# A graph block on one core: x's first four tiles are scaled and rounded on ScalarE, clipped on VectorE

**Profiler page.** How to read it: one execution, slowest core, us unless ns; L and a number is a source line. 1 busy time by engine, 2 the same in 40 slices (tenths; PEclk the granted TensorE clock), 3 DMA queues, 4 the chain that set the end, 5 groups by cost and what they waited for, 6 DMA issues and landing times.

```text
span 482.1 us, 6405 instructions
## 1 busy us (share of the span) xinstructions
PE 472.7 (98%) x2117; PEld 378.2 (78%) x2123; DVE 348.7 (72%) x497; ACT 246.8 (51%) x389; POOL 85.6 (18%) x155
## 2 busy tenths in 40 slices
PE   6899999999999999999999999999999999999997
PEld 2466667888888888888888888888888888888886
DVE  6998887557777966665767765439988858857685
ACT  4797787786698555532231231116685333354430
POOL 4545520131520320000000000002500200403400
PEclk9999999999999999999999999999999999999999
DMA  8996568999999455556555666737994796999984
GB/s 284 345 303 257 193 206 255 338 375 243 332 291 329 139 205 182 175 200 206 202 177 181 204 208 196 232 131 199 190 245 127 177 263 238 221 268 215 284 185 162
DMA packets 45832, 110.41 MB, mean 229 GB/s; under 512 B 4208, under 2 KB 6512, under 8 KB 45808
## 3 DMA queue, kind: packets, MB, share of 16 engines
q1 hardware_dynamic: 38992, 97.40, 60.5%
q0 software_dynamic: 6528, 12.58, 14.8%
q10 hardware_dynamic: 288, 0.13, 0.1%
HBM read 105.91 MB, written 4.19 MB: 228 GB/s over the span
## 4 chain that ended last, share of the span: by engine, by line
PE 95%; DVE 2%; DMA 1%; issue 0%; SPq 0%; ACT 0%; DVEq 0%
PE bank L1405 60%; PE bank L1508 31%; PE bank L1363 3%; DMA wgt<-in_weight 1%; PE bank L1352 1%; PE bank L1376 1%; DVE bn L803 1%; SPq L318 0%; DVE x_sb L1334 0%; DVE xq L830 0%; DVE y L822 0%; DVE wgt L999 0%; DVE wst L962 0%; DVE wgt_q L1010 0%; DVE wgt L1007 0%
## 5 line engine op out<-in xcount | busy, mean ns | idle before, releaser
L1405 PE MATMUL bank<-moving,w_hi 128*128 (+1 forms) x762 | 256.6, 391 | 0.1
L1405 PE MATMUL bank<-moving,w_lo 128*128 128x512 f32 (+1 forms) x506 | 197.1, 389 | 0.0
L1405 PEld LDWEIGHTS bank<-moving,w_hi 128*128 128x128 f32 x762 | 143.0, 188 | 30.6 <-issue 0.4
L870 DVE TENSOR_TENSOR w_lo<-stage_t,w_hi 128x640 fp32r<-128x640 f32 (+2 forms) x78 | 78.4, 1005 | 80.2 <-ACT w_hi L606 80.2
L606 ACT ACTIVATE w_hi<-stage_t 128x640 fp32r<-128x640 f32 (+2 forms) x78 | 68.6, 880 | 121.6 <-PE bank L1405 113.9
L1405 PEld LDWEIGHTS bank<-moving,w_lo 128*128 128x128 f32 x506 | 95.0, 188 | 19.4
L1508 PE MATMUL bank<-w_hi,moving 128*128 128x512 f32 x300 | 92.4, 389 | 0.0
L1508 PEld LDWEIGHTS bank<-w_hi,moving 128*128 128x128 f32 x300 | 56.2, 188 | 11.8 <-DVE w_lo L944 0.2
L1508 PE MATMUL bank<-w_lo,moving 128*128 128x512 f32 x150 | 58.4, 389 | 0.0
L1508 PE MATMUL bank<-third_hi,moving 128*128 128x512 f32 x144 | 44.4, 389 | 0.0
L504 POOL DMA_DIRECT2D stage_a<-in_adj_t x8 | 10.7, 1343 | 177.5 <-DMA stage_a<-in_adj_t 153.6
(11 more groups left out here) (134 smaller groups left out, 456.8 us busy)
## 6 DMA issues: line engine op xcount, KB each, us to landing
stage_t<-in_adj_t SPq DMA_DIRECT2D x38, 512.0 KB, 3.8
stage_a<-in_adj SPq DMA_DIRECT2D x30, 512.0 KB, 4.9
stage_a<-in_adj_t SPq DMA_DIRECT2D x28, 512.0 KB, 5.4
stage_t<-in_adj_t SPq DMA_DIRECT2D x32, 320.0 KB, 5.6
stage_a<-in_adj SPq DMA_DIRECT2D x16, 448.0 KB, 6.3
stage_t<-in_adj_t SPq DMA_DIRECT2D x16, 384.0 KB, 5.2
stage_a<-in_adj SPq DMA_DIRECT2D x16, 384.0 KB, 5.4
stage_t<-in_adj_t POOLq DMA_DIRECT2D x12, 512.0 KB, 11.1
```

Of the source, the lines that this page charges most:

```text
L870: nc.vector.tensor_tensor(lo[:, first:cols], from_transpose(c, n, j)[:, first:cols], hi[:, first:cols].bitcast(F32), ALU.subtract).then_in ...
L1405: mm = nc.tensor.matmul(bank[:, t % BANKS, :], w[:, i * P:(i + 1) * P], mov, start=(first and m == 0), stop=(last and m == len(passes) - 1))
```

**Timings so far.**

| what | value |
|---|---|
| time, median of 3 runs | 484.24 us (483.73 to 484.25) |
| the profiled execution's own time, and its span | 484.05 us, 482.1 us |
| granted TensorE clock, mean | 1.0 of full speed |
| busy: TensorE / VectorE / ScalarE | 472.7 / 348.7 / 246.8 us |
| share of TensorE in the chain that ended last | 95% |
| TensorE busy from 30 to 60 us | 29.77 us |
| VectorE and ScalarE busy from 14 to 18 us | 3.73 and 2.83 us of 4 |
| ReLU of x's tile 1 on ScalarE | from 14.03 us, 0.80 us |
| rounding of x's tile 1 on VectorE | from 15.77 us, 0.43 us |
| ScalarE idle before the support's ReLU of tile 0 | 0.57 us, ends at 15.40 us |

**Reference program.**

```python
h = jnp.maximum(_layernorm(x), 0.0)                  # 2048 x 512
# act_alpha, bit = 4:
x_q = jnp.round(jnp.minimum(h / alpha, 1.0) * 15) / 15 * alpha
support = relu(matmul(x_q / act_delta, weight_q / wgt_delta) * act_delta * wgt_delta)
support_q = act_quant(support)                       # again 15 levels
x = x + adj @ support_q                              # 2048 x 2048 by 2048 x 512
h = jnp.maximum(_layernorm(x), 0.0)
x = x + second_layer(h, adj)                         # a normalised, symmetric adj
```

**Patch.** ScalarE gets a second pass over each of x's tiles 0 to 3, directly behind the ReLU: `y0 * cst[0] + MAGIC`, in place. VectorE's two passes over such a tile (`clip_x`: multiply, minimum; `round_x`: add MAGIC, subtract MAGIC) become one: minimum with MAGIC + 15, subtract MAGIC. Tiles 4 to 15 stay as they were.

```diff
--- before.py
+++ after.py
@@ -559,6 +559,13 @@
                 nc.scalar.activation(y0[:, j % 2, :], x_sb[:, t, :], ACT.Relu, scale=rstd0[:, j:j + 1],
                                      bias=bias0[:, j:j + 1]).then_inc(y_ready, 1)
 
+            def scale_x(j):
+
+                act.wait_ge(cst_done, 2)
+                act.wait_ge(y_ready, j + 1)
+                nc.scalar.activation(y0[:, j % 2, :], y0[:, j % 2, :], ACT.Copy, scale=cst[:, 0:1],
+                                     bias=MAGIC).then_inc(y_clipped, 1)
+
             def copy_turned(n, j):
                 t = 4 * n + j
                 act.wait_ge(turned_ready, t + 1)
@@ -681,19 +688,23 @@
                 nc.scalar.activation(wgt[:, part, :], wgt[:, part, :], ACT.Identity,
                                      bias=wmv[:, 2:3]).then_inc(wgt_centred_act, 1)
             normalise_x(0, 0)
+            scale_x(0)
             split_hi(0, 0, 0)
             act.wait_ge(wgt_clipped, 1)
             nc.scalar.activation(wgt_q[:, :HALF, :], wgt[:, :HALF, :], ACT.Copy, bias=-MAGIC).then_inc(wgt_done_act, 1)
             copy_turned(0, 0)
             normalise_x(0, 1)
+            scale_x(1)
             act.wait_ge(cst_done, 5)
             relu_support(0, 0)
             copy_turned(0, 1)
             normalise_x(0, 2)
+            scale_x(2)
             split_hi(0, 0, 1)
             relu_support(0, 1)
             copy_turned(0, 2)
             normalise_x(0, 3)
+            scale_x(3)
             split_hi(0, 0, 2)
             relu_support(0, 2)
             normalise_x(1, 0)
@@ -830,6 +841,13 @@
                 nc.vector.tensor_scalar(xq[:, j % 2, :], y0[:, j % 2, :], MAGIC, MAGIC, ALU.add,
                                         ALU.subtract).then_inc(xq_ready, 1)
 
+            def clip_rounded_x(j):
+                if j >= 2:
+                    dve.wait_ge(turned_ready, j - 1)
+                dve.wait_ge(y_clipped, j + 1)
+                nc.vector.tensor_scalar(xq[:, j % 2, :], y0[:, j % 2, :], MAGIC + ACT_LEVELS, MAGIC, ALU.min,
+                                        ALU.subtract).then_inc(xq_ready, 1)
+
             def clip_support(n, j):
 
                 dve.wait_ge(sup_ready, 4 * n + j + 1)
@@ -1002,7 +1020,7 @@
             dve.wait_ge(wgt_scaled, 1)
             nc.vector.tensor_scalar(wgt[:, :HALF, :], wgt[:, :HALF, :], MAGIC + WGT_LEVELS, MAGIC - WGT_LEVELS,
                                     ALU.min, ALU.max).then_inc(wgt_clipped, 1)
-            quantise_x(0, 0)
+            clip_rounded_x(0)
             dve.wait_ge(wgt_scaled, 2)
             nc.vector.tensor_scalar(wgt[:, HALF:, :], wgt[:, HALF:, :], MAGIC + WGT_LEVELS, MAGIC - WGT_LEVELS,
                                     ALU.min, ALU.max).then_inc(wgt_clipped, 1)
@@ -1030,14 +1048,14 @@
 
             nc.vector.tensor_scalar(cst[:, 3:4], cst[:, 5:6], 1.0 / ACT_LEVELS, None, ALU.mult).then_inc(cst_done, 1)
             stats_x(0, 3)
-            quantise_x(0, 1)
+            clip_rounded_x(1)
             quantise_support(0, 0)
             split_lo(0, 0, 0)
-            quantise_x(0, 2)
+            clip_rounded_x(2)
             quantise_support(0, 1)
             stats_x(1, 0)
             split_lo(0, 0, 1)
-            quantise_x(0, 3)
+            clip_rounded_x(3)
             moments_x(1, 1)
             clip_support(0, 2)
             aggregate_x(1, 1)
```

**Effect.** The edit hardly moved the run time (+0.16%).

| | before | after |
|---|---|---|
| time, median of 22 runs each | 484.25 us (483.51 to 484.77) | 484.99 us (484.44 to 485.79) |
| ratio, with its 95% interval | | 1.0016 (1.001 to 1.0022) |
| the profiled execution's own time, and its span | 484.05 us, 482.1 us | 485.37 us, 483.6 us |
| busy: TensorE / VectorE / ScalarE | 472.7 / 348.7 / 246.8 us | 474.1 / 347.0 / 249.0 us |

The kernel became slower by 0.74 us; the interval of the ratio is 0.5 to 1.1 us. TensorE's busy time is no measure of it: the trace before holds 2117 matmul records and the trace after 2123, for the same matmuls.

A forecast was written before the change was run, and what follows sets the result against it. No single engine was taken to bound the first 24 us, where TensorE waits for a ScalarE-VectorE chain; afterwards TensorE is nearly always busy. Sum: 484.24 - 0 + 0.8 + 0.2 = 485.2 us, range 484.2 to 486.2.

The forecast's parts named there:

- The main cause: ScalarE's queue before the support's ReLU: x's tile 2 scaling comes between, making the first full step 0.8 us later.
- TensorE's last wait before the first full step: At 22.18 us, TensorE's wait of 0.35 us for w_lo of adjacency tile 1 ends last before that step.
- A pass pushes ScalarE back by 0.75 to 0.85 us: On ScalarE, per tile: a scaled copy of 0.707 us plus waiting for its own ReLU gives this delay.
- Of the delay of tiles 0 and 1, 0.1 to 0.3 us is left: Start-up chain: ScalarE's idle 0.57 us and VectorE's saved passes partly eat the delay, leaving an estimated 0.1 to 0.3 us.
- Nothing saved on VectorE lies between the clip of the support and w_lo: VectorE from 19.42 to 22.18 us: no saved time there, as x's tile 2 was quantised before; size 0.
- What the first full step loses stays to the end: TensorE from about 24 us: busy all but a few tenths, so late or early starts stay in the time.
- The other side: Before the first product: ScalarE's idle time hides added passes, VectorE's saved passes give about 0.8 us, 483.4 us; no separate chance.
- one remainder of 0.2 us: Start-up chain, tiles 0 and 1: the 0.2 us term in the sum, for ScalarE's delay left after idle time and savings.

**Why the prediction was right.**

The prediction was 485.2 us, slower by 0.95 us; measured were 484.99 us against 484.25, slower by 0.74 us (interval of the ratio 0.5 to 1.1 us). The main cause is ScalarE's new pass over x's tile 2: by itself it makes the first full step of the adjacency product 0.83 us later, of 1.01 us in all. The direction, this main term and the time came out; one step reached its number by another way than it said, and one reading needs an addition. Distances in traces are counted here from the start of VectorE's first scaling of the weight, as the weight's arrival shifts single executions by up to 0.84 us. What the prediction said, step by step:

- **The main cause: the scaling of x's tile 2 stands on ScalarE in front of the ReLU of the support's tile 1, for which VectorE and then TensorE already wait.** Shown. With the new passes for tile 2 alone the kernel took 485.07 us against 484.00 in the same session, and in the trace that ReLU and the first full step came 0.83 us later. With the new passes for tiles 0, 1 and 3, and tile 2 as before, it took 484.21 us, a ratio of 1.0004 (0.9996 to 1.0013) that can't be told from no change.
- **TensorE's last wait before the first full step is the 0.35 us for w_lo, the adjacency's rest part.** It was the wait of the weight load only. TensorE's multiplications ran on beneath it (four from 21.29 us, 1.04 us long), so the kernel before had next to no idle TensorE there to win. w_lo and TensorE's earlier work came to that step together; for a delay this is as good as a wait, and it passed on whole: with the change TensorE sits idle for 0.67 us there.
- **A pass pushes ScalarE back by 0.75 to 0.85 us.** It was 0.83 us for tile 0 (from the ReLU's start to that of the split behind it: 12.56 - 11.03 = 1.53 us, where it was 11.23 - 10.53 = 0.70) and 0.81 us for tile 2. The pass itself takes 0.72 us, and 0.09 us go to its waiting for its own ReLU. The Trainium skill's page "ScalarE: Activation LUTs", section "What ACT_TABLE_LOAD costs", gives 186 ns + 0.833 ns per element and 93 ns for each [128,1] pointer operand; for 512 elements and one pointer that is an estimate of 0.706 us. The trace agrees for the kernel's other scaled copy of that size, 0.707 us, and is 0.016 us above it for the new pass (0.722 us).
- **Of the delay of tiles 0 and 1, 0.1 to 0.3 us is left.** It was 0.19 to 0.20 us, but this step named the wrong slack. It had ScalarE's delay partly eaten by ScalarE's idle 0.57 us ahead of the first ReLU of the support. That idle time is gone in the trace after, yet it does not lie on the way to tile 2: this goes from the ReLU of tile 1 through VectorE's rounding and TensorE's transposes to ScalarE's copy of tile 1, for which ScalarE still waits 0.38 us. What ate the delay there was, first, small gaps on ScalarE up to its copy of tile 0, so that the ReLU of tile 1 starts only 0.29 us later and not 0.83, and second, 0.45 us for which the result of that ReLU used to lie until VectorE was free. VectorE's saved pass over tile 1 gave the rest, as the prediction had it: 0.49 us. With ScalarE's passes present and VectorE's two passes kept, the kernel took 485.60 us, 1.60 us more than before in its session, and in the trace its first full step came 0.50 us later than with the change.
- **Nothing saved on VectorE lies between the clip of the support and w_lo.** That stretch takes 1.78 us before and after.
- **What the first full step loses stays to the end.** It does: 1.01 us at that step and 1.01 us at the end.
- **The other side, a gain of 0.8 us from VectorE's passes of tiles 0 and 1.** That path was real, though no faster kernel came of it: with VectorE's single pass and nothing added on ScalarE the kernel took 483.42 us, 0.58 us less than before, and its first full step came 0.70 us earlier. A bias that GpSimd had ready late kept the gain down: VectorE waited 0.20 us for the ReLU that needs it. The passes on ScalarE take more than that back.

So the sum by traces is -0.5 us for the removed VectorE pass over tile 1, +0.8 us for ScalarE's pass over tile 2, and +0.7 us for its passes over tiles 0 and 1, which is what is left of the 1.51 us that ScalarE's passes cost by themselves (1.51 - 0.81) and also how much later the ReLU of tile 2 starts in that trace (0.69 us). The prediction took the first and the last of these as one remainder of 0.2 us, called an estimate, and did not add it up. That the remainder came out right is in part luck, as one of the two slacks behind it was not the one that mattered. The difference that is left, 0.95 us predicted, 1.01 us in the two traces and 0.74 us by the medians, lies inside the interval of the measurement (0.5 to 1.1 us); the profiled executions are single ones, and no run here tells the rest apart.

**What to carry to other kernels.**

Moving a pass from one engine to another is not judged by which of them is busier over the whole span (here ScalarE 51%, VectorE 72%), but by following the last wait of that stage back: TensorE waited for VectorE's w_lo, and VectorE, before that, 0.38 us for ScalarE. In this start-up stage the passes taken off VectorE were worth something at one tile only, tile 1, whose data used to wait for VectorE (0.50 us). The pass put on ScalarE cost its whole length at tile 2, where ScalarE's queue ran without a gap up to the ReLU that VectorE waited for. Of several like pieces of a change, look for the one that stands in front of the last wait: here one of four carried 0.83 us of the 1.01 us, and the one over tile 3, behind that wait, cost nothing.

The pass is also dearer on ScalarE: 0.72 us and a gap of 0.09 us, where the VectorE pass that it replaced took 0.45 to 0.49 us. The Trainium skill, "ScalarE: Activation LUTs", section "Rules for kernel authors", says the same in general: simple multiplications, additions and minima belong on VectorE. For these fp32 passes the traces agree, with 0.72 against 0.45 us.

**What the runs showed of the hardware.**

- A ScalarE instruction that waits for the result of the one in front of it starts 0.09 to 0.10 us after that one's end (17.87 + 0.80 to 18.76), while an independent one starts 0.09 to 0.10 us ahead of that end (18.76 + 0.72 = 19.48, the next at 19.39). Such a dependence therefore costs nearly 0.2 us beside the pass itself. On VectorE the gap is smaller where the second pass waits for the first alone: clip and rounding of tiles 0 and 1 lie 0.03 and 0.04 us apart in the trace before (12.11 + 0.48 to 12.62, 15.28 + 0.45 to 15.77). For tiles 2 and 3, whose rounding also waits for the transposes of an earlier tile, it is 0.11 us.
- The same GpSimd instruction on 128x1 (L450, a power) took 0.55 us at its shortest, 1.24 us in five of the six traces while VectorE scaled the weight, and 2.18 us in the run with VectorE's single pass and nothing added on ScalarE. There it ended at 12.96 us, 0.03 us after the end of a VectorE pass over the weight (12.24 + 0.69); in the trace before it ended at 12.23 us, 0.04 us after the end of an earlier one (11.53 + 0.66). Why it did not end behind that earlier one in the run with 2.18 us is not shown. The Trainium skill, "SBUF — State Buffer", section "SBUF: two separate sides", says that VectorE in a 2-port mode and GpSimd take turns at a shared pair of ports, each for a whole instruction. The ends that meet agree with it; no run here shows the mode of a VectorE pass or isolates the effect. It cost that run 0.44 us of ScalarE's waiting for a bias, of which 0.20 us reached VectorE's rounding, out of the 0.94 us that it was expected to gain.
